# Two small blocks in one phase of 20 units, with the weight loads moved to SyncE and low parts to GpSimd

### Which function is being tuned?

```python
e = stack([tbl_f[ids[:, f]] for f in range(39)], axis=1)       # (1024, 39, 16)
x0 = xk = e
for W in (f0, f1, f2):                                         # (39*39, 128), (128*39, 128), (128*39, 128)
    z = einsum('bfd,bgd->bfgd', x0, xk).reshape(b, f * g, d)
    xk = einsum('bpd,pm->bmd', z, W)
    outs.append(xk)
z = sum(concatenate(outs, axis=1), axis=-1)                    # (1024, 384)
h = concatenate([z, dense_ctx], axis=1)                        # (1024, 400)
h = maximum(h @ W_top1 + b_top1, 0)                            # 512
h = maximum(h @ W_top2 + b_top2, 0)                            # 256
y = h @ W_top3                                                 # (1024, 1)
```

### What does the change do?

Blocks 0 and 1 share one phase of 20 units, in an order of their own (START): six units of block 0, then the two mixed. The layout and layer 0 of block 1 run at fixed places in that phase. Layer 1's weights are loaded by SyncE, in transfers of 4 fields, after the first gather has landed; before, ScalarE's queue issued them at the start. The pieces are 8 instead of 6; VectorE makes the low parts of the first two (16 fields), GpSimd those of the six others (23 fields; before, the last two pieces with 7 fields). VectorE adds up w0 before the last rows are spread, and makes the low part of piece 0 after the products instead of before. ScalarE runs a tiny copy early, so that its table is loaded then. Block 1's layout gets a PSUM bank of its own, TensorE's filler matmuls are spread differently, 13 instead of 15 gathers are issued before the units, and diagonals and layer 2 sums of blocks 0 and 1 move into block 2.

```diff
-GATHERS_BEFORE = 15
-GATHERS_IN = [4, 3, 5, 5, 5, 5, 0, 0, 0, 0]
+GATHERS_BEFORE = 13
+GATHERS_IN = [0, 4, 7, 6, 6, 6, 0, 0, 0, 0]
...
-UNITS = [(b, c, g) for b in range(NB) for g in range(GROUPS) for c in BLOCKS[b]]
+START = [(0, g) for g in range(6)] + [(1, 0), (1, 1), (1, 2), (0, 6), (1, 3), (0, 7), (1, 4), (1, 5), (0, 8),
+                                     (1, 6), (0, 9), (1, 7), (1, 8), (1, 9)]
+UNITS = [(c, c, g) for c, g in START]
+UNITS += [(b, c, g) for b in range(ONCHIP, NB) for g in range(GROUPS) for c in BLOCKS[b]]
...
-W1_PIECES = [(0, 8), (8, 16), (16, 24), (24, 32), (32, 36), (36, F)]
+W1_PIECES = [(0, 8), (8, 16), (16, 20), (20, 24), (24, 28), (28, 32), (32, 36), (36, F)]
...
-WARM_FIRST, WARM_SECOND, WARM_NEXT, WARM_LAST = 10, 1, 1, 2
-W1_BY_POOL = {12: (4, 5)}
+WARM_FIRST, WARM_BETWEEN, WARM_SECOND, WARM_NEXT, WARM_LAST = 6, 2, 1, 1, 2
+W1_BY_POOL = {10: (2, 3), 11: (4, 5), 12: (6, 7)}
...
+SECOND_PLACE, SECOND_ROT, SECOND_L0, SECOND_Z, SECOND_M0 = 2, 3, 5, 3, 6
+HIGH_AT = {2: (4,), 4: (5,), 8: (6, 7)}
...
             sp.dma_start(ids[:, :, IDS_FIRST:], a["ids"][:, :, IDS_FIRST:]).then_inc(s_ids, 16)
+            sp.wait_ge(s_gather[0], 16)
+            for p in range(len(W1_PIECES)):
+                load_w1(sp, p)
             store_x(ONCHIP)
...
-            act.wait_ge(s_ids_first, 16)
             load_w0(act, w0, a["w0"])
-            load_w1(act, 0)
             load_w0(act, w0_swapped, a["w0_swapped"])
-            for p in range(1, len(W1_PIECES)):
-                load_w1(act, p)
-            w1_high(0)
+            act.wait_ge(s_warm, 1)
+            copy(warm[:], warm[:])
             move_cols(0)
             copy_base(0)
+            w1_high(0)
             w1_high(1)
             m0_high(0)
...
             spread_rows(0, 1)
+            dve.wait_ge(s_w0_in, 64)
+            nc.vector.tensor_tensor(w0[0:KR], w0[0:KR], w0_swapped[0:KR], ALU.add).then_inc(s_w0, 1)
             spread_rows(0, 2)
             wrap_cols(0)
-            w1_low(0)
-            dve.wait_ge(s_w0_in, 64)
-            nc.vector.tensor_tensor(w0[0:KR], w0[0:KR], w0_swapped[0:KR], ALU.add).then_inc(s_w0, 1)
             for p in range(NP):
                 products(0, p)
+            w1_low(0)
             w1_low(1)
             m0_low(0)
+            for i in range(GATHERS[1]):
+                spread_rows(1, i)
             layer0_sums(0)
```

More of the change, by code:

```diff
@@ L72 @@
 GROUPS = -(-F // FU)
-UNITS = [(b, c, g) for b in range(NB) for g in range(GROUPS) for c in BLOCKS[b]]
-UNIT0 = [sum(GROUPS * len(x) for x in BLOCKS[:b]) for b in range(NB)]
+START = [(0, g) for g in range(6)] + [(1, 0), (1, 1), (1, 2), (0, 6), (1, 3), (0, 7), (1, 4), (1, 5), (0, 8),
+                                     (1, 6), (0, 9), (1, 7), (1, 8), (1, 9)]
+UNITS = [(c, c, g) for c, g in START]
+UNITS += [(b, c, g) for b in range(ONCHIP, NB) for g in range(GROUPS) for c in BLOCKS[b]]
+PHASES = range(1, NB)
+UNITS_IN = {b: [u for u in UNITS if max(u[0], 1) == b] for b in PHASES}
+FIRST_UNIT = [min(i for i, u in enumerate(UNITS) if u[0] == b) for b in range(NB)]
+LAST_UNIT = [max(i for i, u in enumerate(UNITS) if u[0] == b) for b in range(NB)]
 UR = 5
@@ L154, in gather_rows, with parts_at @@
     return min(at, F - at * i) * CR * len(BLOCKS[b])
-PE_TURN, PE_G, PE_L0 = 1, 9.5, (5, 6, 8)
-DVE_Z, DVE_M0, DVE_SUMS = (0, 0.5, 1.5), 8, 8.5
-POOL_JOIN = 0
[L165 to L170, removed]
+TURN_AT, COLS_AT = {1: 6.5, 2: 5}, {1: 6.5, 2: 5.5}
+Z_AT = {1: (7, 7.5, 8), 2: (5, 5.5, 6.5), 3: (1, 1.5, 2.5)}
+L0_AT = {1: (8, 8.5, 9), 2: (7, 7.5, 8.5)}
+M0_AT, SUMS_AT = {1: (9.5, 9.5), 2: (8.5, 8.5)}, {1: 9.5, 2: 9}
+PE_G, ACT_G, PE_G_FIRST, ACT_G_FIRST = 9.5, (9.5, 9.5), 5, (6, 6.5)
+POOL_JOIN = 0
+ACT_DIAG, ACT_DIAG_FIRST, MERGE_LATER = 6.5, (1, 3), 3
+SECOND_PLACE, SECOND_ROT, SECOND_L0, SECOND_Z, SECOND_M0 = 2, 3, 5, 3, 6
+HIGH_AT = {2: (4,), 4: (5,), 8: (6, 7)}
 def place(b, tenths):
-    return int(tenths * len(BLOCKS[b]) * GROUPS / 10)
-def parts_at(b, tenths, first):
-    return [t if b == 0 else place(b, t) for t in (first if b == 0 else tenths)]
+    return int(tenths * len(UNITS_IN[b]) / 10)
+def parts_at(b, table, usual):
+    return [place(b, t) for t in table.get(b, usual)]
 def cin_tower(nc, a, out):
@@ L239, in cin_tower @@
         y = sb("y", [1, ROWS])
+        warm = sb("warm", [P, 1])
         w1_in = g2[:, 0:F]
@@ L249, in cin_tower @@
                   for b in range(ONCHIP, NB)}
+        s_warm = sem("s_warm")
         s_ids_first = sem("s_ids_first")
@@ L312, in load_w1 @@
             lo, hi = W1_PIECES[p]
-            half = (lo + hi + 1) // 2
-            eng.dma_start(w1_in[:, lo:half], a["w1"][:, lo:half]).then_inc(s_w1_in[p], 16)
-            eng.dma_start(w1_in[:, half:hi], a["w1"][:, half:hi]).then_inc(s_w1_in[p], 16)
+            for f in range(lo, hi, FU):
+                n = min(FU, hi - f)
+                eng.dma_start(w1_in[:, f:f + n], a["w1"][:, f:f + n]).then_inc(s_w1_in[p], 16)
         def load_w0(eng, dst, src):
@@ L324, in h1_bank @@
             return (u_ps[:, (len(UNITS) - UR + m) % UR] if m else m0_ps)[:, 0:ROWS]
-        base_ps = m0_ps[:, 2 * P:3 * P]
+        cols_ps = [m0_ps[:, 0:F], u_ps[:, UR - 1, 0:F]]
+        base_ps = [m0_ps[:, 2 * P:3 * P], u_ps[:, UR - 1, P:2 * P]]
+        spare_ps = u_ps[:, UR - 2, 0:P]
         def rotated(k0, k1):
@@ L463, in _ @@
                     w1_low(p)
-            for b in range(NB):
-                mine = [u for u in POOLED if u[0] == b]
+            for b in PHASES:
+                mine = [u for u in UNITS_IN[b] if u in POOLED]
                 for n, u in enumerate(mine):
@@ L471, in _ @@
                         gather(*todo.pop(0))
-                    if u[1] in FOLDED and u[1] not in JOINED and u == POOLED_OF[u[1]][-1]:
+                    if u[1] in FOLDED and u[1] != 1 and u == POOLED_OF[u[1]][-1]:
                         fold(u[1])
[L474 to L477, removed]
+                    if b == ONCHIP and n == POOL_JOIN:
+                        fold(1)
             assert not todo
@@ L489, in move_cols @@
                     act.wait_ge(s_wrap, 2 * b + 1)
-                copy(x_cols[:, c0:c0 + n, :], m0_ps[:, 0:F * n].rearrange("p (c f) -> p c f", f=F)).then_inc(s_cols, 1)
+                cols = cols_ps[b] if b < ONCHIP else m0_ps[:, 0:F * n]
+                copy(x_cols[:, c0:c0 + n, :], cols.rearrange("p (c f) -> p c f", f=F)).then_inc(s_cols, 1)
             def copy_base(b):
@@ L496, in copy_base @@
                     act.wait_ge(s_z, NP * b)
-                copy(base_sb[0:KR], base_ps[0:KR]).then_inc(s_base_sb, 1)
+                copy(base_sb[0:KR], base_ps[b][0:KR]).then_inc(s_base_sb, 1)
             def m0_high(b):
@@ L502, in m0_high @@
                 if b >= 2:
-                    act.wait_ge(s_u, UNIT0[b - 1])
+                    act.wait_ge(s_u, LAST_UNIT[b - 2] + 1)
                 copy(m0_hi[:, b % 2, 0:width(b)], m0_ps[:, 0:width(b)]).then_inc(s_m0_hi, 1)
@@ L551, in w1_high @@
                 lo, hi = W1_PIECES[p]
-                act.wait_ge(s_w1_in[p], 32)
+                act.wait_ge(s_w1_in[p], 16 * -(-(hi - lo) // FU))
                 copy(w1_hi[:, lo:hi], w1_in[:, lo:hi]).then_inc(s_w1_hi, 1)
-            act.wait_ge(s_ids_first, 16)
             load_w0(act, w0, a["w0"])
-            load_w1(act, 0)
             load_w0(act, w0_swapped, a["w0_swapped"])
-            for p in range(1, len(W1_PIECES)):
-                load_w1(act, p)
-            w1_high(0)
+            act.wait_ge(s_warm, 1)
+            copy(warm[:], warm[:])
             move_cols(0)
             copy_base(0)
+            w1_high(0)
             w1_high(1)
@@ L567, in _ @@
             w1_high(3)
-            act.wait_ge(s_masks, 16)
-            for b in range(NB):
-                for n, u in enumerate(x for x in UNITS if x[0] == b):
+            for b in PHASES:
+                for n, u in enumerate(UNITS_IN[b]):
+                    if b == 1 and n == SECOND_PLACE:
+                        move_cols(1)
+                    for p in HIGH_AT.get(n, ()) if b == 1 else ():
+                        w1_high(p)
+                    if b == 1 and n == SECOND_PLACE:
+                        copy_base(1)
+                    if b == 1 and n == SECOND_M0:
+                        m0_high(1)
                     if b + 1 < NB:
-                        if n == place(b, ACT_COLS):
+                        if n == place(b, COLS_AT.get(b, 1)):
                             move_cols(b + 1)
-                        if b == 0 and n == FIRST_ROT:
-                            copy_base(1)
-                        if n == (place(b, ACT_M0) if b > 0 else FIRST_M0[0]):
+                        if n == place(b, M0_AT.get(b, (7.5, 8))[0]):
                             m0_high(b + 1)
-                    if n == (FIRST_DIAG if b == 0 else place(b, ACT_DIAG) if b + 1 < NB else 0):
+                    for early in range(ONCHIP):
```

(83 more changed lines are left out.)

### What does the profiler show before the change?

The page is one execution under the profiler, slowest core; times in us unless marked ns, Lnnn a source line. Parts: engine busy times, 40 slices in busy tenths (PEclk is TensorE's granted clock), DMA queues, the critical chain, the costliest instruction groups (busy, mean ns, idle before and its releaser), DMA issues.

```text
span 194.3 us, 3160 instructions; the slowest of 8 cores (190.4 to 194.3 us)
## 1 busy us (share of the span) xinstructions
PE 178.2 (92%) x884; PEld 144.4 (74%) x884; DVE 136.8 (70%) x382; ACT 122.8 (63%) x432; POOL 139.4 (72%) x128
## 2 busy tenths in 40 slices
PE   0926698999999999999999999999999999979995
PEld 0826587787778878877887787768878878868994
DVE  0119267697895997699689949994998798983012
ACT  0033176385875895798579767965896998872002
POOL 3777228899997799999999998998797398270000
PEclk9985559999999999999999999999999999999999
DMA  1998562264245103972393149532300000000000
GB/s 26 230 290 203 43 159 53 22 142 79 23 106 111 17 8 72 265 218 25 92 266 74 14 104 267 136 91 32 106 0 0 2 0 5 2 0 0 3 0 0
DMA packets 32086, 15.97 MB, mean 82 GB/s; under 512 B 20647, under 2 KB 29892, under 8 KB 32068
## 3 DMA queue, kind: packets, MB, share of 16 engines
q1 hardware_dynamic: 28456, 12.03, 27.2%
q10 hardware_dynamic: 2268, 3.42, 6.3%
q0 software_dynamic: 1344, 0.32, 2.9%
HBM read 14.64 MB, written 1.12 MB: 81 GB/s over the span
## 4 chain that ended last, share of the span: by engine, by line
PE 84%; DMA 4%; issue 4%; another core or an unknown queue 3%; DVE 2%; ACT 1%; POOL 1%; DVEq 0%; ACTq 0%
PE u_ps L848 21%; PE u_ps L849 19%; PE u_ps L852 19%; PE m_ps L828 12%; PE g_ps_low L877 5%; PE g_ps_low L867 3%; DMA emb<-in_tables,at_row 3%; PE u_ps L882 1%; DMA ids<-in_ids 1%; PE m_ps L817 1%; DVE z L620 1%; PE m_ps L882 1%; POOL emb L401 1%; PE m_ps L794 1%
## 5 line engine op out<-in xcount | busy, mean ns | idle before, releaser
L483 ACT ACTIVATE prod<-u_ps,x_cols 128x128 f32<-128x128 f32 x300 | 85.9, 379 | 29.6 <-PE u_ps L852 24.4
L679 DVE SCALAR_TENSOR_TENSOR acc_v<-u_ps,x_cols,acc_v 128x128 f32<-128x128 f32 x284 | 78.1, 339 | 18.3 <-issue 18.1
L848 PE MATMUL u_ps<-w_hi,m_hi 128*128 128x512 f32 (+1 forms) x160 | 70.0, 438 | 2.8 <-ACT m_hi L483 1.7
L424 POOL TENSOR_TENSOR acc_p<-acc_p,prod 128x512 f32<-128x512 f32 (+1 forms) x50 | 63.4, 1269 | 12.1 <-DVE prod L687 4.0
L849 PE MATMUL u_ps<-w_lo,m_hi 128*128 128x512 f32 (+1 forms) x160 | 63.0, 393 | 0.0
L852 PE MATMUL u_ps<-w_hi,m_lo 128*128 128x512 f32 (+1 forms) x160 | 62.9, 393 | 0.0
L401 POOL DMA_INDIRECT emb<-in_tables,at_row x42 | 47.4, 1129 | 8.4 <-issue 4.8
L848 PEld LDWEIGHTS u_ps<-w_hi,m_hi 128*128 128x128 f32 x160 | 30.4, 190 | 13.1 <-DVE acc_v L679 3.5
L852 PEld LDWEIGHTS u_ps<-w_hi,m_lo 128*128 128x128 f32 x160 | 30.4, 190 | 6.6
L849 PEld LDWEIGHTS u_ps<-w_lo,m_hi 128*128 128x128 f32 x160 | 30.6, 191 | 5.0
L828 PE MATMUL m_ps<-z,w 120*128 120x256 f32 (+1 forms) x140 | 30.5, 352 | 0.7 <-issue 0.7
(11 more groups left out here) (73 smaller groups left out, 135.2 us busy)
## 6 DMA issues: line engine op xcount, KB each, us to landing
x_rot<-x_block SPq DMA_DIRECT2D x6, 480.0 KB, 7.9
x_rot<-x_block SPq DMA_DIRECT2D x6, 360.0 KB
g<-in_w ACTq DMA_DIRECT2D x8, 256.0 KB
w<-in_w SPq DMA_DIRECT2D x4, 512.0 KB
x_block<-emb SPq DMA_DIRECT2D x24, 32.0 KB
wt<-in_wt SPq DMA_DIRECT2D x1, 768.0 KB
x_rot<-x_block SPq DMA_DIRECT2D x6, 120.0 KB
emb<-in_tables,at_row POOLq DMA_INDIRECT x42, 3.3
```

Of the source, the lines that this page charges most:

```text
L424: nc.gpsimd.tensor_tensor(acc_p[:, slot, 0:n], before, prod[:, POOLED.index(u) % PR, 0:n], ALU.add)\
L483: return nc.scalar.activation(dst, src, ACT.Copy, **kw)
L679: nc.vector.scalar_tensor_tensor(acc, u_ps[:, i % UR, M * f:M * (f + 1)], x_cols[:, c, FU * g + f:FU * g + f + 1], acc, ALU.mult, ALU.add)\
L848: nc.tensor.matmul(bank, m_hi, w_hi, start=True, stop=False)
```

### How long did it take before?

| what | before |
|---|---|
| time, median of 3 runs | 196.28 us (196.04 to 199.34) |
| profiled execution: time / span of its slowest core | 196.15 us / 194.3 us |
| TensorE (PE) busy | 178.2 us, 92% |
| GpSimd (POOL) busy | 139.4 us, 72% |
| VectorE (DVE) busy | 136.8 us, 70% |
| ScalarE (ACT) busy | 122.8 us, 63% |

### What did the forecast say?

TensorE was taken as busy without a gap from about 42 to 175 us, so gains lie before that: 196.3 - 5 (start) - 1.8 (joint phase) = 189.5 us, range 186 to 195 us.

### Faster or slower?

The edit cost 7.8% of the run time.

The changed kernel took 213.01 us median (211.39 to 215.44 us), the kernel before 197.81 us (196.04 to 219.68 us) in the same comparison. Over undisturbed runs the ratio is 1.078, 95% interval 1.074 to 1.083: 7.8% slower. The profiled execution took 211.61 us; its slowest core, core 5, has a span of 209.8 us, the others 200.7 to 209.7 us.

What follows compares the result with a forecast made beforehand.

Steps and rivals of the forecast that it cites:

- The start: Before the first unit: weights held back and two VectorE pieces (2.3 us) off the chain bring it from 23.75 to near 18.5 us.
- The joint phase: Blocks 0 and 1: block 0's units fill block 1's chain time, 20 units about 23 us instead of 24.7, 1.5 to 2 us saved.
- The later blocks: Blocks 2 to 5: 25 gathers instead of 20 on GpSimd, busy 15.26 of 18.14 us; waits may return part of the gain.
- The strongest way to lose: Blocks 1 to 5: GpSimd behind by low parts and gathers, TensorE waits for buffers, about 199 us; slower by over 2% 0.10.

### Why was the prediction wrong?

The main cause: the change thins the gathers, with which GpSimd fetches the embedding rows x, from 22 to 17 ahead of block 2, and it leaves TensorE's layout of block 4 and of the blocks after it at a tenth of the block before. So x is not there when the layout's turn comes. TensorE waits 6.5 to 7.8 us for block 4 on every core, then runs units at half clock, and the stretch from block 3 to block 4 takes 25.0 to 27.5 us instead of 17.8 to 17.9 us; from block 3 to block 7 it is 84.4 to 87.5 us instead of 73.2 to 73.3 us. With nothing but the two lists of gathers put back that stretch takes 71.1 to 73.7 us, and the kernel took 201.4 us beside 197.0 us. With the gathers left thinned and the layouts moved to half of the block before, the wait for block 4 shrinks to 0 to 3.2 us, the stretch takes 72.5 to 77.3 us, and the two cores that reach block 2 early need 186.9 and 188.6 us for the whole.

- **The start: about 5 us saved, first unit near 18.5 us. Right on seven of eight cores.** The first unit starts at 17.04 us on the slowest core, 6.7 us earlier than on the slowest core before; the first gather's rows are used at 8.03 us instead of 9.35 us, the third's at 9.88 us instead of 13.98 us. Core by core the low part of m0 of block 0 comes 2.7 to 5.4 us earlier on seven cores. On core 3 it comes 1.5 us later, at 25.0 us, behind waits of up to 11.0 us that the profile puts down to no instruction of the core; its span, 209.7 us, is as long as the slowest. The sum of w0 now runs at 8.88 us, between two spreads of gathered rows, and the low part of piece 0 behind the products:

```profile
8.88 1.08 DVE L753 TENSOR_TENSOR w<-w,prod 120x896 f32<-120x896 f32 x1
...
14.01 1.21 DVE L741 TENSOR_TENSOR w_lo<-g,w_hi 128x1024 fp32r<-128x1024 f32 x1
```

- **The joint phase: "about 23 us instead of 24.7". Wrong.** It took 33.2 us on the slowest core and 26.4 us on the core with the shortest span. Counted from the low part of m0 of block 0 to that of block 2, it takes 25.0 to 32.2 us over the eight cores, before 22.5 to 24.5 us. The estimate took a steady block as its model, in which no engine waits for its neighbour. In the joint phase block 1's chain runs over VectorE, which on core 5 was held for 3.19 us in one of three spreads of rows while GpSimd made low parts (alone: 0.29 us), and then over block 2's products, for which TensorE waited 2.0 us; the granted clock over the phase was 0.79. Core 5, timeline of VectorE, then of TensorE:

```profile
18.20 3.59 DVE L657 TENSOR_TENSOR e_x<-emb,row_sel 104x128 f32<-104x128 f32 x3
...
21.65 1.03 PE L815 MATMUL u_ps<-field_sel,e_x 104*128 104x13 f32 x4 [1.99 <-DVE e_x L657]
...
39.83 1.53 PE L851 MATMUL m_ps<-z,w 120*128 120x256 f32 x6 [1.98 <-DVE z L639]
```

  What the start had won was used up there on that core: the low part of m0 of block 2 starts 2.2 us later than on the slowest core before.
- **The later blocks: taken as unchanged, with GpSimd's extra gathers as "part of the gain may be given back". Wrong, and this step decided.** The forecast counted the gathers as work (25 instead of 20 in blocks 2 to 5) on an engine with slack, gave that no term in its sum, and did not ask by when each must have landed. Between the sums of block 2 they come 2.4 to 4.6 us apart (56.94, 59.37, 62.34, 66.90 us on the slowest core), so being a few gathers behind means x of block 4 loaded at 71.99 us instead of 53.69 us. The trace before held what was needed: a load issued at 53.69 us and its layout at 68.64 us. Of these 15 us the landing takes 5 to 8 us (5.2 us for this load in the changed kernel; median of such loads before 7.8 us), so there were 7 to 10 us to spare against a move of 18 us.
- **The strongest way to lose: 199 us, by waits for free buffers. The right engine, the wrong wait, and too small.** A wait of TensorE for a buffer, 2.4 to 4.1 us on six cores, did appear, but only when the gathers were put back among the sums of the joint phase. The low parts on GpSimd, named first, were not what made x late: with 16 of the 23 fields of low parts back on VectorE the layout of block 4 still waited 5.8 to 8.0 us.
- **How the 15 us come together.** The slowest core's span grew by 15.5 us: 2.5 us up to block 3, 13.0 us from there to block 7, and nothing behind it. The 13 us are the late x: with the gathers put back the same stretch takes 71.1 to 73.7 us, much as before, and about 11 us came off the time. About 4.5 us remain then (201.4 against 197.0 us). In the profiled execution what is lost then lies ahead of block 3, whose low part of m0 starts at 68.28 us on the slowest core, before at 64.67 us: there the start's gain goes in the joint phase and in the wait for the buffer. How that rest splits is not settled; a theory that the low parts on GpSimd feed it found no support, since moving them to VectorE as well left the five cores that start in time at 193.2 to 197.2 us, against 192.5 to 196.7 us without that move. What the waits that belong to no instruction are was not found; the kernel before has them too, of 2.2 to 6.0 us on three cores, the longest on its slowest. The prediction read that one as the time of layer 0; layer 0's matmuls ended at 21.68 us there and the high part of m0 started only at 23.42 us, so 1.7 us of it is not theirs.

### What carries over to other kernels?

When transfers are re-spaced on a queue that is served in program order, write down for each buffer two times of the trace: when its load has landed and when its first reader's turn comes; the slack between them, not the engine's busy share, is what the change may spend. A place in a program that holds one buffer's early reader (here, layout at a tenth of the block) has to move together with the issue of that buffer, for all blocks and not only for the first. And on several cores the slowest counts: a start that is faster on seven cores and held on one, as on core 3 here, is not a faster start for the kernel.

### What did the runs show of the hardware that was not expected?

- **VectorE beside GpSimd.** A spread of rows on VectorE (two inputs in SBUF, 104x128) takes 0.29 us alone. With the low parts of pieces 2 to 5 on GpSimd, 5 of 24 cores in three traces had one of 3.0 to 3.25 us and 5 more one of about 1.4 us; with those low parts on VectorE no core of 16 had one over 0.35 us. The Trainium skill, page "SBUF — State Buffer", section "SBUF: two separate sides", says that the port pair shared by the two is an exclusive lock, which a VectorE operation with two SBUF inputs and a GpSimd operation that reads SBUF hold against each other for a whole instruction. The traces agree in size: with the layouts late, on core 2, one spread took 3.25 us, ending 0.17 us after two GpSimd low parts of 2.49 us together. The order of the records alone does not tell who goes first: that spread's record began 0.59 us ahead of the first low part and still ended behind both. A gather was being issued on GpSimd at that moment (18.65 to 19.60 us), but beside another gather two spreads took their usual 0.48 us together (at 17.52 us), so whether a gather holds the ports is not shown. Products that take 0.95 us took 2.10 us (37.58 us, changed kernel, core 5) beside a sum on GpSimd at 37.59 us.
- **The clock after a wait.** TensorE's granted clock was 1.00 up to the 7 us wait for x, and 0.50, the lower of its two levels (1.2 and 2.4 GHz), for the 5 us after it; the chain's rows have 0.43 us for a matmul there and 0.24 us elsewhere. Eleven matmuls of units fall in that time, so the clock adds about 11 x 0.19 = 2 us to the wait (windows of the changed kernel):

```profile
77.20:82.20 5.00, 4.96 (x13) 3.92 (x14) 3.44 (x8) 1.38 (x5) 0.68 (x2) 0.50 0.28 42
82.20:88.00 5.80, 5.80 (x27) 4.78 (x26) 3.82 (x15) 3.43 (x12) 5.34 (x5) 0.99 0.07 7
```

- **A third clock that stayed.** In the kernel before with thinned gathers six of eight cores had a mean granted clock of 0.81 to 0.84 in the profiled execution, and from 90 us to 185 us core 0 stood at 0.81 in every stretch looked at, while cores 2 and 3 had 1.00 there. The Trainium skill, page "TensorE: Matmul & The Clock Gate", section "Seeing it yourself", tells of a peak-current limit that takes a die to 13/16 of the clock (0.8125). The level agrees; that a whole die takes it does not, by cores 2 and 3 beside 0 and 1. In every execution whose clocks were kept, the cores with a mean granted clock under 0.88 are whole pairs of neighbours (0 and 1, 2 and 3, 4 and 5, 6 and 7), one to three pairs of them. This kernel met it in all six of its executions, the changed kernel with only low parts moved to VectorE in three of five and the one with late layouts in two of six, the others in none of those. Why is open; the readings by core above are of cores that did not have it.
